# Selective scan in four blocks: the eighth x tile of the next block moves into the seventh turn, z two places later, and the turns are written out

## The chip, the cores and the metric

One core of a Trainium2 chip runs the whole program. The time is the device time of one execution in microseconds; lower is better. The engines are PE (TensorE, matrix products), DVE (VectorE), ACT (ScalarE), POOL (GpSimd) and SP (SyncE, which here only issues DMAs). Each engine works through its own list of instructions in order and waits on semaphores for the others.

## The reference

Two transformer layers on 2 x 1024 tokens of width 512: attention and a masked dense layer, then a selective scan and a layer with low-rank experts, with a layer norm before and after each. The change is in the scan layer:

```
proj = hidden_states @ in_proj_w ; x, z = split(proj)        # 1024 channels each
xc   = silu(conv4(x) + conv_b)                               # causal, 4 taps
ssm  = xc . x_proj_w ; dt_r, Bm, Cm = rmsnorm(32 | 16 | 16 rows of ssm)
dt   = softplus(dt_r . dt_proj_w + dt_bias)
h_t  = exp(dt_t * A) * h_{t-1} + dt_t * B_t * x_t            # 16 states per channel
y    = (sum_n h_t[n] * C_t[n] + D * xc) * silu(z) ; out = y . out_proj_w
```

## The kernel before

**Tiling.** The 2048 tokens are four blocks of 512 (`NB`, index `k`, 0 to 3; `LAST` is 3), the 1024 channels eight tiles of 128 (`MT`, index `m`). A turn is one tile of one block, `T = k * MT + m`. Its 16 states (`NS`, index `n`) are the places of the turn: each engine's `turn` loops over the places, and what else has to be done is hung on a place with `if n == ...`. Blocks 0 and 1 are one sequence, 2 and 3 the other; inside a sequence the scans of the second block start from kept states.

**One place.** ACT makes `exp(dt * A)` into PSUM (L1791). DVE multiplies `u = dt * x` by the rows of B, two states at a time (`drive`, L2089), and scans (L2115); four of the 16 drives are POOL's (L1907). POOL multiplies the scanned states by the rows of C (L1919), PE sums the products in PSUM (`add_state`, L1518), and at place 3 of the next turn DVE gates that sum with `silu(z)` (`gate`, L1992). `u` is made by POOL (`take_u`, L1898) and copied to PSUM by ACT (`copy_u`, L1683) before the next turn's first drive.

**Beside the scan.** During block k the x tiles of block k+1 are made: PE multiplies the tokens by the weights at places 0 and 1 (`project_x`, L1379), ACT evicts (`take_x`, L1609 to L1613), DVE adds three taps (`tap`, L1976), and ACT applies the silu at place 2 of the next turn (`silus`, L1626). `count_x` (L1408) sums the x tiles into the 64 rows of dt, B and C. The turn's z is made at places 9 to 12 (`project_z`, L1398, `Z_LATE = 9`); its silu (L1621) follows in `silus`, between two loads of ACT's tables. `step_sizes` (PE, L1428), `softplus` (ACT, L1672 to L1676) and `steps` (DVE, L1984) make the next turn's dt.

**The end of a block.** In the eighth turn (`last`) x, z at places 3 to 6, both silus (place 10), the norm (`squares`, `mean_square`, `roots`, `rms`: L1638, L1413, L1643, L2079, places 10 to 13), the first step size of the next block (place 14) and, after place 15, its `u` follow one another. With the norm written, SP writes its rows to DRAM (L1296) and reads them back as eight broadcasts of 1 MB over all partitions (L1316), each when the rows of the block before are done with. SP's list for the eighth turn of block 2 has other loads ahead of that:

```python
if last and k == LAST - 1:
    load_y(0)
    base_weights()        # waits for s.pz, LAST * MT
if scans and from_on(k * MT + m, 1):
    store(k, m, par)
if last and px:
    broadcast(k + 1)
```

`base_weights` (L1256 to L1262) overwrites tokens that z still reads, so it waits for all z products up to the end of block 2.

**The last block.** Beside the scan of block 3 the layers behind it run for the first eight token tiles (`out_beside`): output product, norms, gate product (`gate_low`, L1472, read by DVE in `pick`, L2026), base and expert products.

**Order.** Nothing plans at run time: the order is what the lists say. `turns` runs turns 0 to 2 written out, turns 3 to 6 in a counted loop of two passes of two turns (waits then compare with registers), and turn 7 written out; in the last block all are written out.

Of the kernel before, what the change touches and what calls it, by code (L numbers as in the profile page):

```python
# [20 lines left out]
P = 128  # L21
# [5 lines left out]
BLK = 512  # L27
# [947 lines left out]
Z_LATE = 9  # L975
# [56 lines left out]
def scan_stage(nc, ctx, ps, keep, work, xnT, room, weights_in, w_in, bc, x2_out, y_out, w_tail, w_gate_low, base_b, w_up, expert_ids, out):  # L1032
# [21 lines left out]
    with ExitStack() as mem:  # L1054
# [11 lines left out]
        xc = sb("xc", [P, MT, BLK])  # L1066
        sz = sb("sz", [P, BLK])
# [126 lines left out]
        with nc.Block() as block:  # L1194
            @block.sync
            def _(sp):
# [144 lines left out]
                for k in range(NB):  # L1341
                    turns(sp, k, turn)
# [16 lines left out]
            def _(pe):  # L1359
# [6 lines left out]
                def project_x(k, m, par, c, bank=PX):  # L1366

                    T = k * MT + m
                    if c == 0:
                        pe.wait_ge(wx[par], weights(k, m, par))  # L1370
                        if k >= 0:
                            pe.wait_ge(s.dts, T + 1)
                            if from_on(T, 1):
                                pe.wait_ge(s.zs, T)
                        else:
                            pe.wait_ge(i1.ev, TB)
                            if m >= 2:
                                px_read(m - 1)
                    mm = pe.matmul(ps[:, bank, :], wxr[:, par, c, :], xnT[:, c, (k + 1) * BLK:(k + 2) * BLK],  # L1379
                                   start=(c == 0), stop=(c == KC - 1))  # L1380
                    if c == KC - 1:
                        mm.then_inc(s.px, 1)

                def project_z(k, m, par, c):

                    T = k * MT + m
                    if c == 0:
                        pe.wait_ge(wz[par], weights_z(k, m, par))
                        if from_on(T, 1):
                            pe.wait_ge(s.zs, T)  # L1390
                        if k == LAST:
                            pe.wait_ge(s.dts, min(T + 2, NB * MT))
                            pe.wait_ge(o.ev, m)
                        elif kind(k, m)[4]:
                            px_read(T + MT + 1)
                        else:
                            pe.wait_ge(s.dts, T + 2)
                    mm = pe.matmul(ps[:, PX, :], wzr[:, par, c, :], xnT[:, c, k * BLK:(k + 1) * BLK],  # L1398
                                   start=(c == 0), stop=(c == KC - 1))
                    if c == KC - 1:  # L1400
                        mm.then_inc(s.pz, 1)

                def count_x(k, m, par):

                    pe.wait_ge(s.xc, (k + 1) * MT + m + 1)
                    pe.wait_ge(s.xw_sel, (k + 1) * MT + m + 1)
                    first, last = kind(k, m)[3:]
                    pe.matmul(ps[:, PXP, :], xw_one[:, par, :], tile(xc, m), start=first, stop=last).then_inc(s.xp, 1)  # L1408
# [103 lines left out]
                def turn(k, m, par):  # L1512
                    T = k * MT + m
                    scans, px, pz, first, last = kind(k, m)

                    def add_state(n):
                        pe.wait_ge(s.hc, T * NS + n + 1)
                        pe.matmul(ps[:, PY, :], keep.ident[:], hc[:, n % HC_RING, :],  # L1518
                                  start=False, stop=(n == NS - 1)).then_inc(s.ys, 1)

                    for n in range(NS):

                        if px and 2 * n < KC:
# [9 lines left out]
                        if px and n == 8 and not first:  # L1533
                            if isinstance(m, int) and m == 1:
                                pe.wait_ge(s.dt_in, k + 1)
                                pe.wait_ge(s.bc_sb, k + 1)
                            count_x(k, m - 1, 1 - par)
                        if last and px and n == 9:
                            count_x(k, m, par)
                        if last and px and n == 10:  # L1540
                            mean_square(k)
                        if last and px and n == 12:
                            step_sizes(T + 1, 0, True, px)
                        if scans and n == Y_LAG:

                            if from_on(T, 1):
                                pe.wait_ge(s.gate, T)
                            pe.wait_ge(s.skip_sel, T + 1)
                            pe.matmul(ps[:, PY, :], skip[:, par, :], tile(xc, m), start=True, stop=False).then_inc(s.skip, 1)
# [33 lines left out]
                for k in range(NB):  # L1583
                    turns(pe, k, turn)
# [14 lines left out]
            def _(act):  # L1599
# [23 lines left out]
                def silu_x(k, m, par):  # L1623

                    act.wait_ge(s.conv, TAPS * ((k + 1) * MT + m + 1))
                    act.activation(tile(xc, m), acc_of(k, m, par), ACT.Silu).then_inc(s.xc, 1)  # L1626
# [129 lines left out]
                def turn(k, m, par):  # L1756
                    T = k * MT + m
                    scans, px, pz, first, last = kind(k, m)
                    for n in range(NS):
                        if not first and n == 2:  # L1760
                            silus(k, m - 1, 1 - par)
                        if px and n == (5 if last else 6):
                            take_x(k, m, par)
                        if n == 5 and (scans and not last or last and px):
                            select(T + 1, 0 if last else m + 1, 1 - par)
                        if last and px and n == 10:
                            silus(k, m, par)
                        if scans and not last and n == 10:
                            softplus(T + 1)
                        if px and n == 5:  # L1770
# [11 lines left out]
                        if scans and first and n == 0:  # L1782
                            copy_u(T)
                        if scans and not last and n == NS - 1:
# [70 lines left out]
                for k in range(NB):  # L1855
                    turns(act, k, turn)
# [18 lines left out]
            def _(pool):  # L1875
# [15 lines left out]
                def take_u(q, m, par):  # L1891
# [6 lines left out]
                    pool.tensor_tensor(u_sb[:], dts[:, par, :], tile(xc, m), ALU.mult).then_inc(s.u, 1)  # L1898
# [10 lines left out]
                def turn(k, m, par):  # L1909
                    T = k * MT + m  # L1910
                    scans, px, pz, first, last = kind(k, m)
                    if scans:
                        for n in range(NS):
# [9 lines left out]
                            if not last and n == 11:  # L1923
                                take_u(T + 1, m + 1, 1 - par)
# [4 lines left out]
                    if last and px:  # L1929
                        take_u(T + 1, 0, 0)  # L1930
# [19 lines left out]
                for k in range(NB):  # L1950
                    turns(pool, k, turn)
# [7 lines left out]
            def _(dve):  # L1959
# [132 lines left out]
                def turn(k, m, par):  # L2092
# [3 lines left out]
                    for n in range(NS):  # L2096
# [22 lines left out]
                        if px and n == 0:  # L2119
# [12 lines left out]
                        if last and px and n == 14:  # L2132
# [74 lines left out]
                for k in range(NB):  # L2207
                    turns(dve, k, turn)
# [132 lines left out]
```

## Time and profile before

| | before |
|---|---|
| median of 3 runs (lowest to highest) | 2187.0 us (2183.96 to 2189.75) |
| profiled execution, device time | 2190.68 us |
| span of its trace | 2188.8 us |
| mean granted clock of TensorE | 0.951 |
| busy: PE, DVE, ACT, POOL | 1906.6, 1681.4, 1239.0, 989.5 us |
| DVE in the scan stage | 9 tenths or more in most slices |

The scan's four blocks run from about 1020 to 2040 us of the span; before it lie attention and the dense layer, behind it some 145 us for the remaining token tiles. In a row of windows there follow on the stretch its length and the busy times (with counts) of PE, PE's weight loads, DVE, ACT and POOL, then TensorE's granted clock as a share of full speed, the busy share of the DMA engines and their GB/s. In a timeline row x2 is the number of instructions merged; a matmul in float32 has two records.

### The profile page before, as it was taken

The page shows a single profiled execution, that of the slowest core. Times are in us where ns is not written, and L with a number is a line of the kernel's source. Part 1 is how long each engine was busy: PE and PEld are TensorE (multiplying, and loading weights), DVE is VectorE, ACT ScalarE, POOL GpSimd, SP SyncE. Part 2 cuts the span into 40 slices and gives each one's busy share as a digit, 9 for nine tenths or more (in the row PEclk, how much of TensorE's full clock was granted, in tenths as well). Part 3 has the DMA queues.
Part 4 walks back from the last instruction along what each step waited for, and adds up shares of the span by engine and source line. Part 5 has one row for each costly group of instructions (what it writes and reads, how often), then busy time and mean ns, then how long its engine had stood idle before and what let it go on. Part 6 is the DMA issues. An engine that isn't in the chain of part 4 may idle for free. (4 is left out here: it accounts for less than half of the span.)

```text
span 2188.8 us, 28318 instructions
## 1 busy us (share of the span) xinstructions
PE 1906.6 (87%) x7500; PEld 821.8 (38%) x7500; DVE 1681.4 (77%) x2483; ACT 1239.0 (57%) x2576; POOL 989.5 (45%) x775
## 2 busy tenths in 40 slices
PE   5899999999999879866888888887888888888895
PEld 2344444344444235432333333332333333333442
DVE  6678578567776337596999999998999889899532
ACT  2266565555665722156676656655776655666453
POOL 1000000000000011123999889997999887777321
PEclk9799999999999989987999989999999999999998
DMA  7244253351542232024100140005000341110400
GB/s 185 54 86 85 49 93 65 68 87 40 83 79 62 74 121 70 10 89 196 30 27 22 45 163 29 28 21 218 29 30 25 110 152 34 49 39 29 130 25 20
DMA packets 105520, 155.78 MB, mean 71 GB/s; under 512 B 15182, under 2 KB 69198, under 8 KB 101151
## 3 DMA queue, kind: packets, MB, share of 16 engines
q1 hardware_dynamic: 105375, 154.08, 26.8%
q8 instruction: 62, 1.02, 0.2%
q14 instruction: 83, 0.68, 0.1%
HBM read 119.47 MB, written 34.08 MB: 70 GB/s over the span
## 5 line engine op out<-in xcount | busy, mean ns | idle before, releaser
L1919 POOL TENSOR_TENSOR hc<-hs,work 128x512 f32<-128x512 f32 x512 | 672.9, 1332 | 143.0 <-DVE hs L2115 132.6
L1518 PE MATMUL ps<-hc,identity 128*128 128x512 f32 x1024 | 523.7, 624 | 26.2 <-POOL hc L1919 23.6
L1791 ACT ACTIVATE ps<-dts,na 128x512 f32<-128x512 f32 x512 | 345.6, 683 | 173.6 <-DVE hs L2115 172.5
L531 ACT ACTIVATE probs<-ps 128x512 f32<-128x512 f32 (+1 forms) x608 | 316.6, 577 | 223.4 <-PE ps L421 135.0
L2115 DVE TENSOR_TENSOR_SCAN hs<-ps,state,dbx 128x512 f32<-128x512 f32 x256 | 318.4, 1270 | 18.1 <-ACT ps L1791 15.9
L2115 DVE TENSOR_TENSOR_SCAN hs<-ps,dbx 128x512 f32<-128x512 f32 x256 | 304.4, 1210 | 20.2 <-ACT state L1754 9.3
L721 POOL TENSOR_TENSOR t_sin<-q_swap,cos_sin 128x512 f32<-128x512 f32 x32 | 41.6, 1301 | 601.3 <-DVE q_swap L608 601.3
L1518 PEld LDWEIGHTS ps<-hc,identity 128*128 128x128 f32 x1024 | 191.3, 197 | 320.5 <-issue 171.5
L645 DVE TENSOR_REDUCE mx<-ps 128x1 f32<-128x512 f32 (+3 forms) x432 | 271.4, 666 | 35.4 <-PE ps L385 19.4
L2089 DVE TENSOR_TENSOR dbx<-ps,work 128x1024 f32<-128x1024 f32 x192 | 230.9, 1203 | 12.0 <-ACT ps L1683 12.0
L385 PE MATMUL ps<-k,q 96*128 96x512 bf16 (+3 forms) x768 | 228.3, 337 | 9.2 <-DVE mx L645 5.5
L645 DVE TENSOR_REDUCE nm<-ps 128x1 f32<-128x384 f32 (+3 forms) x176 | 105.9, 640 | 157.4 <-PE ps L388 156.1
L418 PE MATMUL ps<-q,k 99*128 99x512 bf16 (+3 forms) x768 | 211.7, 329 | 15.3 <-ACT probs L531 5.0
L352 PE MATMUL ps<-tokens,weights 128*128 128x512 f32 (+1 forms) x384 | 203.5, 623 | 10.1 <-ACT q_raw L483 6.5
L1398 PE MATMUL ps<-tokens,weights 128*128 128x512 f32 x256 | 141.5, 636 | 50.8 <-DVE dts L1984 50.8
L432 PE MATMUL ps<-probs,va 128*32 128x512 f32 (+3 forms) x1536 | 159.9, 499 | 5.4 <-ACT probs L531 4.9
L1907 POOL TENSOR_TENSOR dbx<-u_sb,work 128x512 f32<-128x512 f32 x128 | 162.6, 1270 | 0.0
L385 PEld LDWEIGHTS ps<-k,q 96*128 96x128 bf16 x768 | 74.6, 98 | 166.3 <-DVE mx L645 91.9
L891 POOL TENSOR_TENSOR work<-x_sb,up 128x512 f32<-128x512 f32 x16 | 20.2, 1265 | 237.4 <-DVE up L924 237.4
L1379 PE MATMUL ps<-tokens,weights 128*128 128x512 f32 x256 | 121.6, 622 | 3.9 <-DVE dts L1984 1.9
L418 PEld LDWEIGHTS ps<-q,k 99*128 99x128 bf16 x768 | 72.9, 98 | 117.2 <-ACT probs L531 64.0
L388 PE MATMUL ps<-mask_b,ident_b 128*128 128x128 bf16 x512 | 101.9, 225 | 0.8 <-issue 0.8
(215 smaller groups left out, 2487.7 us busy)
## 6 DMA issues: line engine op xcount, KB each, us to landing
work<-bc_d SPq DMA_DIRECT2D x32, 1024.0 KB, 13.4
weights<-in_w_in SPq DMA_DIRECT2D x64, 256.0 KB, 2.7
split_parts<-parts SPq DMA_DIRECT2D x32, 384.0 KB, 5.3
k<-split_parts SPq DMA_DIRECT2D x96, 128.0 KB, 4.5
q<-split_parts SPq DMA_DIRECT2D x96, 128.0 KB, 4.4
y_d<-yo SPq DMA_DIRECT2D x32, 256.0 KB, 2.1
weights<-in_w_qkv SPq DMA_DIRECT2D x8, 768.0 KB, 4.5
probs<-in_L_attn_x SPq DMA_DIRECT2D x4, 1024.0 KB, 12.2
```

What stands on the lines that cost most here:

```text
L352: mm = pe.matmul(pr_ps, w3[:, par, w, k, :], xnT[:, k, tokens(base, tb)], start=(k == 0), stop=(k == KC - 1))
L385: mm = pe.matmul(bank[:, y * w:y * w + w], q6[0:QK, head, i * P:i * P + P], k6[0:QK, head, BLK * p:BLK * p + w], start=True, stop=not diag)
L418: mm = pe.matmul(slot[:, y * w:y * w + w], k6[:, head, j * P:j * P + P], q6[:, head, hi - w:hi], start=True, stop=not diag)
L432: mm = pe.matmul(o_ps[VW * h:VW * h + VW, lo:hi], va[:, j, VW * h:VW * h + VW], probs[:, j % 2, h, lo:hi], start=(j == 0), stop=(n in COPY ...
L531: act.activation(probs[:, j % 2, h:h + heads, hi - w:hi], st_ps[u % SLOTS][:, 0:heads * w].rearrange("p (x n) -> p x n", x=heads), ACT.Exp ...
L645: dve.tensor_reduce(out, bank[:, 0:heads * w].rearrange("p (x n) -> p x n", x=heads), AX.X, ALU.max, negate=True).then_inc(a.max_rd, 1)
L1518: pe.matmul(ps[:, PY, :], keep.ident[:], hc[:, n % HC_RING, :], start=False, stop=(n == NS - 1)).then_inc(s.ys, 1)
L1791: act.activation(ps[:, PDA + DA_SLOT[n], :], dts[:, par, :], ACT.Exp, scale=col(na, m, n)).then_inc(s.da, 1)
L1907: pool.tensor_tensor(dbx[:, n % RING, :], u_sb[:], bcb[:, n, :], ALU.mult).then_inc(s.dbp, 1)
L1919: pool.tensor_tensor(hc[:, n % HC_RING, :], hs[:, n % RING, :], bcb[:, NS + n, :], ALU.mult).then_inc(s.hc, 1)
L2089: dve.tensor_tensor(dbx[:, n % RING:n % RING + 2, :], u.unsqueeze(1).broadcast_to([P, 2, BLK]), bcb[:, n:n + 2, :], ALU.mult).then_inc(s.d ...
L2115: dve.tensor_tensor_scan(hs[:, n % RING, :], ps[:, PDA + DA_SLOT[n], :], dbx[:, n % RING, :], 0.0 if zero_start else col(state, m, n), ALU ...
```

## The change

- `turns` has no loop any more: all eight turns of each block are written out.
- The eighth x tile is made in the seventh turn, beside the seventh: product at places 6 and 7 into another PSUM bank (`PZ`), eviction at place 12, taps at places 13 to 15. Its silu stands with the seventh tile's, at place 3 of the eighth turn. As block k still reads its own eighth tile then, a second buffer `xc_more` takes turns with it (`xc_of`).
- In the eighth turn the counts move to place 1, the norm's mean to 4, squares to 6, roots to 9, `rms` (both) to 8, the step size's product to 8, softplus to 13 and `steps` to 12. `u` follows the POOL product of place 12 and is copied by ACT at place 15, not at place 0 of the next turn. The silu of the eighth z moves to place 2 of the next block's first turn.
- z is made at places 11 to 14 in every turn (`Z_LATE = 11`), in the eighth too, which had it at 3 to 6.
- SP's lists stay as they were.

```diff
-Z_LATE = 9
+Z_LATE = 11
+        xc_more = sb("xc_more", [P, BLK])
+        def xc_of(k, m):
+            return xc_more[:] if m == MT - 1 and k % 2 else xc[:, m, :]
-        def turns(eng, k, turn):
-            if k == LAST:
-                for m in range(MT):
-                    turn(k, m, m % 2)
-                return
-            apart = 3
-            for m in range(apart):
-                turn(k, m, m % 2)
-            with eng.Fori(0, (MT - 1 - apart) // 2) as i:
-                for step in range(2):
-                    turn(k, i * 2 + (apart + step), (apart + step) % 2)
-            turn(k, MT - 1, 1)
+        def turns(k, turn):
+            for m in range(MT):
+                turn(k, m, m % 2)
...
# PE, turn
-                        if px and 2 * n < KC:
+                        if px and not last and 2 * n < KC:
                             project_x(k, m, par, 2 * n)
                             project_x(k, m, par, 2 * n + 1)
-                        c = n - (KC - 1 if last and px else Z_LATE)
+                        if px and m == MT - 2 and 6 <= n < 6 + KC // 2:
+                            for c in range(2 * n - 12, 2 * n - 10):
+                                project_x(k, MT - 1, 1, c, PZ)
+                        c = n - Z_LATE
-                        if last and px and n == 9:
-                            count_x(k, m, par)
-                        if last and px and n == 10:
+                        if last and px and n == 1:
+                            count_x(k, MT - 2, 0)
+                            count_x(k, MT - 1, 1)
+                        if last and px and n == 4:
+                            pe.wait_ge(s.zs, T)
                             mean_square(k)
-                        if last and px and n == 12:
+                        if last and px and n == 8:
                             step_sizes(T + 1, 0, True, px)
...
# ACT, silus and turn
-                    if k < LAST:
+                    if k < LAST and m < MT - 1:
                         act.wait_ge(s.skip, T + 1)
                         act.wait_ge(s.u, T + 1)
                         silu_x(k, m, par)
+                    if k < LAST and m == MT - 2:
+                        silu_x(k, MT - 1, 1)
-                        if not first and n == 2:
-                            silus(k, m - 1, 1 - par)
-                        if px and n == (5 if last else 6):
+                        if n == (3 if last else 2) and T:
+                            silus(*divmod(T - 1, MT), 1 - par)
+                        if px and not last and n == 6:
                             take_x(k, m, par)
+                        if px and m == MT - 2 and n == 12:
+                            take_x(k, MT - 1, 1, PZ)
+                            select_x(k, MT - 1, 1)
-                        if last and px and n == 10:
-                            silus(k, m, par)
-                        if last and px and n == 11:
+                        if last and px and n == 6:
                             squares(k)
+                        if last and px and n == 9:
+                            roots(k)
                         if last and px and n == 13:
-                            roots(k)
-                        if last and px and n == 15:
                             ...
                             softplus(T + 1)
-                        if scans and not last and n == NS - 1:
+                        if n == NS - 1 and T + 1 < NB * MT:
                             copy_u(T + 1)
...
# POOL, turn
-                            if not last and n == 11:
-                                take_u(T + 1, m + 1, 1 - par)
+                            if n == (12 if last else 11) and T + 1 < NB * MT:
+                                take_u(T + 1, (m + 1) % MT, 1 - par)
-                    if last and px:
-                        take_u(T + 1, 0, 0)
...
# DVE, turn
+                        if px and m == MT - 2 and n == 10:
+                            head(k, MT - 1, 1)
-                        at = 6 if last else 7
-                        if px and at <= n < at + CONV - 1:
-                            tap(k, m, par, n - at)
+                        if px and not last and 7 <= n < 7 + CONV - 1:
+                            tap(k, m, par, n - 7)
+                        if px and m == MT - 2 and n >= NS - TAPS:
+                            tap(k, MT - 1, 1, n - (NS - TAPS))
-                        if last and px and n == 11:
+                        if last and px and n == 8:
                             rms(k, RK, NX, bcT, s.bc_out, 16 * (k + 1), s.bc_sb)
+                            rms(k, 0, RK, dtT, s.dtm, (k + 1) * MT, s.dt_in)
                         if last and px and n == 12:
-                            rms(k, 0, RK, dtT, s.dtm, (k + 1) * MT, s.dt_in)
-                        if last and px and n == 14:
                             steps(T + 1, 0)
```

## Rows read from the trace of the kernel before

**Rows 1.** DVE's waits, 1020 to 2030 us: total us, times, longest.

```profile
DVE hs L2115 <- ACT ps L1791: 24.3, 27, 4.0
DVE dbx L2089 <- ACT ps L1683: 12.0, 4, 3.3
```

**Rows 2.** Windows from step size to step size: straight turn, loop turn, first loop turn.

```profile
1558.50:1587.35 28.85, 24.95 (x54) 9.51 (x54) 28.12 (x29) 20.28 (x47) 27.31 (x22) 1.00 0.09 28
...
1646.07:1675.59 29.52, 26.10 (x54) 10.36 (x54) 28.12 (x29) 20.31 (x47) 27.27 (x22) 0.94 0.10 27
...
1100.66:1129.84 29.18, 26.04 (x54) 10.41 (x54) 28.10 (x29) 20.38 (x47) 27.28 (x22) 0.94 0.10 28
```

**Rows 3.** DVE's timeline, eighth turn of block 0: start, us, operation, [idle before <-releaser].

```profile
1248.67 2.41 DVE L2115 TENSOR_TENSOR_SCAN hs<-ps,dbx 128x512 f32<-128x512 f32 x2 [2.28 <-ACT ps L1791]
1251.83 0.74 DVE L2079 SCALAR_TENSOR_TENSOR bcT<-ps,nw,keep_rows 32x512 f32<-32x512 f32 x1 [0.75 <-ACT keep_rows L1645]
...
1262.89 1.23 DVE L2089 TENSOR_TENSOR dbx<-ps,work 128x1024 f32<-128x1024 f32 x1 [3.29 <-ACT ps L1683]
```

**Rows 4.** Timeline of ACT, then POOL, same eighth turn.

```profile
1244.23 1.28 ACT L1626 ACT_TABLE_LOAD   x1 [4.72 <-DVE acc L1976]
...
1262.20 0.60 ACT L1683 ACTIVATE ps<-u_sb 128x512 f32<-128x512 f32 x1 [3.75 <-POOL u_sb L1898]
...
1260.90 1.26 POOL L1898 TENSOR_TENSOR u_sb<-dts,xc 128x512 f32<-128x512 f32 x1
```

**Rows 5.** Timeline of DVE, ACT, POOL and PE where a straight turn begins.

```profile
1565.90 1.20 DVE L2089 TENSOR_TENSOR dbx<-ps,work 128x1024 f32<-128x1024 f32 x1
...
1571.30 2.34 DVE L2115 TENSOR_TENSOR_SCAN hs<-ps,dbx 128x512 f32<-128x512 f32 x2 [0.64 <-ACT ps L1791]
...
1568.69 0.58 ACT L1621 ACTIVATE sz<-ps 128x512 f32<-128x512 f32 x1
...
1559.76 2.50 POOL L1919 TENSOR_TENSOR hc<-hs,work 128x512 f32<-128x512 f32 x2
1562.22 1.27 POOL L1898 TENSOR_TENSOR u_sb<-dts,xc 128x512 f32<-128x512 f32 x1
1563.44 6.32 POOL L1919 TENSOR_TENSOR hc<-hs,work 128x512 f32<-128x512 f32 x5
...
1569.42 3.66 PE L1379 MATMUL ps<-tokens,weights 128*128 128x512 f32 x8
```

**Rows 6.** PE's wait before z: all 21; one; and the granted clock around it.

```profile
PE ps L1398 <- DVE dts L1984: 50.8, 21, 2.6
...
1588.15 1.10 PE L1398 MATMUL ps<-tokens,weights 128*128 128x512 f32 x2 [2.46 <-DVE dts L1984]
...
1588.00:1589.00 1.00, 0.85 (x2) 0.49 (x3) 1.00 (x2) 0.27 (x2) 1.00 (x2) 1.00 0.00 0
...
1590.00:1591.00 1.00, 1.00 (x2) 0.34 (x1) 1.00 (x2) 0.00 (x0) 1.00 (x1) 0.50 0.00 0
```

**Rows 7.** Timeline of PE, ACT and DVE at a turn's end in the last block.

```profile
1928.11 1.12 PE L1518 MATMUL ps<-hc,identity 128*128 128x512 f32 x2 [1.33 <-POOL hc L1919]
...
1932.11 1.28 ACT L1621 ACT_TABLE_LOAD   x1
...
1938.71 1.28 DVE L2115 TENSOR_TENSOR_SCAN hs<-ps,state,dbx 128x512 f32<-128x512 f32 x1 [0.57 <-ACT ps L1791]
```

**Rows 8.** SP's timeline before block 3; a window of the DMAs; landing of the broadcasts.

```profile
1730.95 1.77 SPq L1260 DMA_DIRECT2D tokens<-in_w_tail  x4
...
1739.65 0.34 SPq L1296 DMA_DIRECT2D bc_d<-bcT  x1
1741.29 3.42 SPq L1316 DMA_DIRECT2D work<-bc_d  x7
...
1737.00:1738.00 1.00, 0.41 (x1) 0.00 (x0) 1.00 (x1) 1.00 (x3) 0.98 (x1) 1.00 0.31 104
...
DMA to landing us min/median/max: 6.4/13.5/17.2
```

More of the change, by code:

```diff
@@ L1341, in _ @@
                 for k in range(NB):
-                    turns(sp, k, turn)
+                    turns(k, turn)
                 sp.wait_ge(s.dbx, NB * MT * (NS - NPD))
@@ L1370, in project_x @@
                         pe.wait_ge(wx[par], weights(k, m, par))
-                        if k >= 0:
+                        if k >= 0 and bank == PX:
                             pe.wait_ge(s.dts, T + 1)
@@ L1374, in project_x @@
                                 pe.wait_ge(s.zs, T)
+                        elif k >= 0:
+                            px_read(T + MT - 1)
                         else:
@@ L1393, in project_z @@
                             pe.wait_ge(o.ev, m)
-                        elif kind(k, m)[4]:
-                            px_read(T + MT + 1)
                         else:
@@ L1407, in count_x @@
                     first, last = kind(k, m)[3:]
-                    pe.matmul(ps[:, PXP, :], xw_one[:, par, :], tile(xc, m), start=first, stop=last).then_inc(s.xp, 1)
+                    pe.matmul(ps[:, PXP, :], xw_one[:, par, :], xc_of(k + 1, m), start=first, stop=last).then_inc(s.xp, 1)
                 def mean_square(k):
@@ L1532, in turn @@
                             step_sizes(T + 1, 1 - par, False, px)
-                        if px and n == 8 and not first:
-                            if isinstance(m, int) and m == 1:
+                        if px and n == 8 and not first and not last:
+                            if m == 1:
                                 pe.wait_ge(s.dt_in, k + 1)
@@ L1548, in turn @@
                             pe.wait_ge(s.skip_sel, T + 1)
-                            pe.matmul(ps[:, PY, :], skip[:, par, :], tile(xc, m), start=True, stop=False).then_inc(s.skip, 1)
+                            pe.matmul(ps[:, PY, :], skip[:, par, :], xc_of(k, m), start=True, stop=False).then_inc(s.skip, 1)
                             for late in range(Y_LAG):
@@ L1583, in _ @@
                 for k in range(NB):
-                    turns(pe, k, turn)
+                    turns(k, turn)
                 for i in range(WITH_SCAN, NT + 2):
@@ L1625, in silu_x @@
                     act.wait_ge(s.conv, TAPS * ((k + 1) * MT + m + 1))
-                    act.activation(tile(xc, m), acc_of(k, m, par), ACT.Silu).then_inc(s.xc, 1)
+                    act.activation(xc_of(k + 1, m), acc_of(k, m, par), ACT.Silu).then_inc(s.xc, 1)
                 def select_x(k, m, par):
@@ L1781, in turn @@
                             out_beside(m, n)
-                        if scans and first and n == 0:
+                        if n == 0 and T == 0:
                             copy_u(T)
-                        if scans and not last and n == NS - 1:
+                        if n == NS - 1 and T + 1 < NB * MT:
                             copy_u(T + 1)
@@ L1855, in _ @@
                 for k in range(NB):
-                    turns(act, k, turn)
+                    turns(k, turn)
                 silus(LAST, MT - 1, 1)
@@ L1897, in take_u @@
                         pool.wait_ge(s.dbp, q * NPD)
-                    pool.tensor_tensor(u_sb[:], dts[:, par, :], tile(xc, m), ALU.mult).then_inc(s.u, 1)
+                    pool.tensor_tensor(u_sb[:], dts[:, par, :], xc_of(q // MT, m), ALU.mult).then_inc(s.u, 1)
                 def drive(k, m, T, n):
@@ L1950, in _ @@
                 for k in range(NB):
-                    turns(pool, k, turn)
+                    turns(k, turn)
                 for i in range(WITH_SCAN, NT + 3):
@@ L2118, in turn @@
                             out_beside(m, n)
-                        if px and n == 0:
+                        if px and not last and n == 0:
                             head(k, m, par)
+                        if px and m == MT - 2 and n == 10:
+                            head(k, MT - 1, 1)
                         if scans and n == 3 and from_on(T, 1):
                             gate(T - 1, 1 - par)
-                        at = 6 if last else 7
-                        if px and at <= n < at + CONV - 1:
-                            tap(k, m, par, n - at)
+                        if px and not last and 7 <= n < 7 + CONV - 1:
+                            tap(k, m, par, n - 7)
+                        if px and m == MT - 2 and n >= NS - TAPS:
+                            tap(k, MT - 1, 1, n - (NS - TAPS))
                         if scans and not last and n == 10:
                             steps(T + 1, 1 - par)
-                        if last and px and n == 11:
+                        if last and px and n == 8:
                             rms(k, RK, NX, bcT, s.bc_out, 16 * (k + 1), s.bc_sb)
+                            rms(k, 0, RK, dtT, s.dtm, (k + 1) * MT, s.dt_in)
                         if last and px and n == 12:
-                            rms(k, 0, RK, dtT, s.dtm, (k + 1) * MT, s.dt_in)
-                        if last and px and n == 14:
                             steps(T + 1, 0)
@@ L2207, in _ @@
                 for k in range(NB):
-                    turns(dve, k, turn)
+                    turns(k, turn)
                 stats_second(WITH_SCAN - 1)
```

2 lines of the change are left out of this document (1 added, 1 removed).

## The prediction

> **What bounds the kernel now.** The busy times of the whole span come first, but they are means over stages, and the change touches only the scan stage, some 1,000 us of four blocks. So DVE's waits in that stage come next: it waits little, and most of it has two causes, ACT's exponentials (24.3 us) and the copy of u (12.0 us) [rows 1]. In blocks 0 to 2 DVE's own list therefore sets the pace: from one step size to the next 28.85 us pass in a turn written out straight, with 28.1 us of DVE busy [rows 2]. POOL (27.3 us) and PE (25 us) are close behind. DVE's timeline around a block's end shows where the rest goes: three idles of 2.28, 0.75 and 3.29 us in one eighth turn [rows 3]. ACT and POOL tell their causes: ACT sits at the two silus until the eighth x tile's taps are done, and u is made only after the last product of the turn, then copied [rows 4].
>
> **The loop goes.** Turns 3 to 6 of blocks 0 to 2 ran in a counted loop; now all are written out. The work is the same. A loop turn takes 29.53 us where a straight one takes 28.85, DVE busy alike at 28.1; the first loop turn of a block takes 29.18 [rows 2]. So a block gives back 0.33 + 3 x 0.67 = 2.3 us, and three blocks 7.0 us. Bounds: 6.0 to 7.5, as block 1's turns scatter. The Trainium skill (Advanced Engine Details and Errata, Control Flow Timing) gives 51 ns for a branch and 108 ns for one with a compare. Were that all that leaves, six loop passes would give an estimated 1.0 us and the sum 6.0 us more; the trace's 0.67 us a turn disagrees.
>
> **Block ends 0 to 1 and 1 to 2.** In the eighth turn the idles of 2.28 us (silus) and 0.75 us (norm) and the 3.29 us for u go [rows 3]. The three taps only change turns, and the two norm products stay. ACT's silus at place 3 hold DVE for 0.15 instead of 0.64 us at place 2 (four of ACT's operations more, but DVE is a tap and a scan later), and a 0.26 us loop stall goes: 2.28 + 0.75 + 3.29 + 0.5 + 0.3 = 7.1 us. New is this: u is now made after the product of place 12, not 11, and ACT copies it ahead of the exponential of place 15. From the end of scan 9 POOL does six operations of 1.25 us (product 9, dbx 13, products 10 to 12, u), 7.5 us, then copy 0.6 and exponential 0.67, with 0.2 of handover 8.9 us. DVE comes to scan 15 after five scans of 1.14, two of its other operations (1.2 and 0.6): 7.5 us. So it waits 1.4 us, a stall that no row of before shows; from a normal turn, where the same chain is just in time, to this sum it is 0 to 1.4. I take 1.4. The silu of z at place 2 of the next block finds its product ready then, 0 to 0.4 us more. Gain 5.5 us an end, 11.0 for two (8 to 13).
>
> The row broadcasts don't take the gain back there. They start when the norm is written, now at place 8, some 13 us (seven scans, two drives, a norm product, a step size, the 1.4 us) ahead of the next block's first drive; the first lands 6.4 us after its issue [rows 8].
>
> **Block end 2 to 3.** SP works in order, and here its list has `base_weights()` ahead of `broadcast(k + 1)`. It waits for z product 24, that is, the eighth turn's z. Before, that was made at places 3 to 6; now at 11 to 14, and behind the step sizes of place 12. The norm is early, its broadcast isn't. Four z products and three sums between them take 7 x 0.86 + 0.16 = 6.2 us (four such products stand there with 3.66 us [rows 5]) after the step size, which is 0.4 us after the turn's last scan ends. From that product P: the base loads take until the DMA engines drain, 6.4 us in the trace (issue 1730.95, engines running out in 1737 to 1738) [rows 8]; the 64 KB write then 0.6, and the first broadcast 6.4. Its landing is P + 13.4, or 13.8 us after the last scan, where before the drive came 3.4 us after it. Were the write not held up, it would be the issues (3.3), 1.64 and 6.4: P + 11.3. I take 13.4, as all of them are on one queue. The turn itself ends 7.1 - 3.3 - 1.4 = 2.4 us earlier. So this end costs 13.8 - 3.4 - 2.4 = 8.0 us (5.5 to 10), instead of a gain of 5.5.
>
> The Trainium skill (DMA: Bandwidth & Descriptors, Queues, rings and completion order) says that each DMA engine takes descriptors in ring order. By that the write is behind the weights, and 13.4 holds; without it 11.3 would, 2 us less in the sum. No row of before has the two together.
>
> **z two places later, blocks 0 to 2.** PE waited for the step size ahead of z in 21 turns, 50.8 us in all [rows 6]. That wait hid nothing on DVE's path, so removing it brings nothing. What counts is when z's last product is there: ACT starts the silu of z 2.8 us after the last scan (1565.9 to 1568.69), and the exponential behind its table load already holds DVE 0.64 us [rows 5]. Any lateness is paid in full. New order from the rows of one turn: POOL's product 10 ends 1561.0; PE adds it until 1561.95; then z, sum 11, z until 1564.5; product 12 is there at 1564.7, after u; sum 12, z, sum 13, z: 1568.2, and 0.16 for the tail. That is 2.5 us after the scan, 0.3 in time. But TensorE has two levels: after such a wait the granted clock fell from 1.00 to 0.50 (2.4 to 1.2 GHz) in the stretch behind the wait [rows 6], and the run from first to last z took 7.7 to 7.9 us instead of 6.2 in nine of the 21 turns. The new order has waits for products 9 and 10 (1.9 and 1.4 us) where it had one of 2.46, so I assume as many. Then 1.45 us are lost, 0.25 of it in the wait for product 12: z is 0.85 us late, at 43% of 18 turns (the seventh and eighth have room): 18 x 0.43 x 0.8 = 6.2 us. Bounds: 0 (no slow run) to 15 (each).
>
> **z two places later, block 3.** PE waits for POOL's product 12 until 1928.11 [rows 7]. Before, z was over then; now sum 12, z, a base product, sum 13 and the last z follow: 1928.1 + 5 x 0.86 + 0.16, about 1932.65. ACT began its table load at 1932.11 without a wait, and the chain behind it (silu, table, exponential, second norm) ends in DVE's idle of 0.57 us at 1938.71. So 0.55 us a turn, seven turns: 3.8 us (0 to 6). PE's end of the last turn moves by 1.05 us; some 0.5 of it counts, as the last gate waits for PE.
>
> **The seventh turn's extra work** is costed at nothing: four x products (3.4 us) go into PE's waits for POOL and the step size; ACT's four evictions and the copy of x weights (1.9 us) go between the exponentials of places 11 and 12, where ACT is idle, though by my reckoning with only 0.15 us to spare. Without that cover it would be up to 1.9 us at each of three ends.
>
> **Sum.** -7.0 - 11.0 + 8.0 + 6.2 + 3.8 + 0.5 = +0.5 us against the profiled execution's 2190.68 us, which is 3.7 above the median of the runs shown. Carried to the median: 2187.0 + 0.5, some 2188 us.
>
> **The rivals.** z is in time everywhere: with no late silu 10.0 us of cost go, 2178 us. For it: 12 of 21 turns ran at full clock, and the room is positive there. Against: nine didn't.
> SP isn't held at the last block end, or the wait there is covered: 8.0 + 5.5 us less, 2174. Against it is the order of SP's list.
> Slower: z is late in all 18 turns, as PE's clock falls in each; the place is ACT's silu of z at place 2, the point 2.8 us after the last scan, the price 0.85 us a turn: 18 x 0.85 - 6.2 = 9 us more, 2197. For it: two waits in a row where there was one.
> The eighth turn's stall only moves: u, copied ahead of the last exponential, and the early norm hold DVE as long as before: 11.0 us more, 2199.
> The written-out turns run no faster than the loop's, because the 0.67 us has another cause than the loop: 7.0 us more, 2195. Against it is that straight and loop turns differ at the same DVE busy time. The Trainium skill's branch times (same page and section) come near this case.
>
> **How the numbers follow.** A difference under 0.3% (6.6 us) can't be told from none. Forecast 2188: 0.46 (its own range 2181 to 2194). z in time: 0.20. SP not held: 0.05. z late in all: 0.13. Stall moves: 0.06. No gain from the loop: 0.06. Several small gains at once, 2180 and less: 0.04. Faster is 0.20 + 0.05 + 0.04 = 0.29, same 0.46, slower 0.25. The range leaves out the 2174 and 2199 cases and the outer part of the third rival: 2176 to 2197.
>
> **What the profile would show.** Right: all turns of blocks 0 to 2 near 28.9 us (29.5 with a carried state); no idle over 1.5 us in the eighth turns; at the third block end DVE's first drive waiting some 14 us for a broadcast, with SP's write of the norm behind the base loads; DVE idle at place 2 mostly 0.6, in some turns 1.4 us. The prediction is wrong if that long wait isn't there, if the idle at place 2 is the same in all turns, or if the last block's turns grow by more than 1 us.

## The result, and the profile after

The changed kernel takes 2196.34 us (median of five runs, 2193.76 to 2199.09), the kernel before 2187.0. The ratio is 1.0034, with a 95% interval of 1.0021 to 1.0048: slower by some 7 us (9 by the medians). The prediction was 2188, with 2176 to 2197 as its range. The time lies inside, but at its upper end and above the 2181 to 2194 of the likeliest case, where the prediction had put another one.

The trace of after belongs to an execution of 2193.76 us, span 2191.4. That is the lowest of its runs, where the trace of before stands above the median of its own. So this pair is only 3 us apart, and the sizes below were also timed by experiments. DVE's waits, the whole scan stage (total us, times, longest):

```profile
DVE hs L2117 <- ACT ps L1795: 39.8, 36, 3.8
DVE dbx L2091 <- DMA work<-bc_d: 13.3, 1, 13.3
DVE logit L2028 <- PE ps L1468: 6.0, 7, 0.9
...
DVE dbx L2091 <- ACT ps L1686: 2.1, 1, 2.1
```

Against [rows 1], the wait for the copy of u has shrunk from 12.0 to 2.1 us. But the wait for ACT's exponentials has grown from 24.3 to 39.8, and a single wait of 13.3 us for a broadcast is new.

Where the exponentials are late shows in DVE's timeline, two ordinary turns of block 2 and then its end:

```profile
1570.36 2.34 DVE L2117 TENSOR_TENSOR_SCAN hs<-ps,dbx 128x512 f32<-128x512 f32 x2 [1.92 <-ACT ps L1795]
...
1599.19 1.22 DVE L2117 TENSOR_TENSOR_SCAN hs<-ps,dbx 128x512 f32<-128x512 f32 x1 [0.64 <-ACT ps L1795]
...
1743.27 1.22 DVE L2117 TENSOR_TENSOR_SCAN hs<-ps,dbx 128x512 f32<-128x512 f32 x1 [1.45 <-ACT ps L1795]
1757.81 1.23 DVE L2091 TENSOR_TENSOR dbx<-ps,work 128x1024 f32<-128x1024 f32 x1 [13.32 <-DMA work<-bc_d]
```

The first row is place 2 of a late turn: 1.92 us of idle where [rows 5] has 0.64. The second is an in-time turn, a repeat of [rows 5]. The third is the new stall at scan 15 of an eighth turn, the fourth the first drive of block 3. ACT's rows for the same two turns say who is late: at the silu of z it waits for PE's z product in the one and for nothing in the other.

```profile
1567.73 0.60 ACT L1622 ACTIVATE sz<-ps 128x512 f32<-128x512 f32 x1 [1.17 <-PE ps L1394]
...
1596.57 0.58 ACT L1622 ACTIVATE sz<-ps 128x512 f32<-128x512 f32 x1
```

PE's rows ahead of these two silus, late turn first. Both have the same two waits for POOL, 1.77 and 1.33 us; but behind them the z product takes 1.92 us in the one and 1.02 in the other.

```profile
1556.40 1.12 PE L1514 MATMUL ps<-hc,identity 128*128 128x512 f32 x2 [1.77 <-POOL hc L1923]
1558.86 1.62 PE L1514 MATMUL ps<-hc,identity 128*128 128x512 f32 x2 [1.33 <-POOL hc L1923]
1560.27 1.92 PE L1394 MATMUL ps<-tokens,weights 128*128 128x512 f32 x2
...
1586.53 1.13 PE L1514 MATMUL ps<-hc,identity 128*128 128x512 f32 x2 [1.77 <-POOL hc L1923]
1588.98 1.12 PE L1514 MATMUL ps<-hc,identity 128*128 128x512 f32 x2 [1.33 <-POOL hc L1923]
1589.94 1.02 PE L1394 MATMUL ps<-tokens,weights 128*128 128x512 f32 x2
```

The granted clock of the same stretches (columns as in [rows 2]) is the difference: 0.50, that is 1.2 GHz, behind the waits of the late turn, and 1.00, 2.4 GHz, in the other. The last three rows are whole turns from step size to step size: two late ones and one in time.

```profile
1558.00:1559.00 1.00, 0.14 (x1) 0.14 (x2) 1.00 (x2) 0.81 (x2) 1.00 (x2) 1.00 0.00 0
...
1560.00:1561.00 1.00, 1.00 (x2) 0.34 (x1) 1.00 (x2) 0.00 (x0) 1.00 (x2) 0.50 0.00 0
...
1590.00:1591.00 1.00, 1.00 (x4) 0.52 (x3) 1.00 (x2) 0.00 (x0) 1.00 (x2) 1.00 0.00 0
...
1526.31:1556.28 29.97, 26.25 (x54) 10.32 (x54) 28.09 (x28) 20.39 (x47) 27.35 (x22) 0.94 0.08 26
1556.28:1586.41 30.13, 26.39 (x54) 10.27 (x54) 28.12 (x29) 20.39 (x47) 27.39 (x22) 0.94 0.09 27
1586.41:1615.23 28.82, 24.94 (x54) 9.60 (x54) 28.09 (x28) 20.27 (x47) 27.26 (x22) 1.00 0.09 27
```

This holds without exception for the 18 ordinary turns (those that begin at the second to the seventh step size of blocks 0 to 2): the twelve that take 29.8 us or more (30.6 in block 1) have a mean clock of 0.90 or 0.94, and the six at 28.8 (29.5) have 1.00. Their sum is 536.7 us, where 18 turns without lateness take 522.7 (six of 28.8 in each even block, six of 29.5 in block 1): 14.0 us.

The block end 2 to 3 in SP's timeline, the write in the view of the DMA issues (KB each, us from issue to landing), and SP's wait:

```profile
1745.53 1.76 SPq L1256 DMA_DIRECT2D tokens<-in_w_tail  x4
...
1749.10 0.32 SPq L1292 DMA_DIRECT2D bc_d<-bcT  x1
1753.45 4.79 SPq L1312 DMA_DIRECT2D work<-bc_d  x8
```

```profile
bc_d<-bcT SPq DMA_DIRECT2D x1, 64.0 KB, 4.3
```

```profile
SPq L1256 <- PE ps L1394: 30.4, 1, 30.4
```

SP stood at the base loads until z product 24. They go out at 1745.53, the write of the norm behind them lands after 4.3 us, and the first broadcast goes out at 1753.45 and releases DVE 4.4 us later.

In the last block the forecast was wrong in sign. Three turns of before, then two of after, in rows as [rows 2]:

```profile
1805.02:1843.31 38.29, 34.48 (x84) 15.11 (x83) 34.62 (x46) 23.26 (x44) 27.89 (x23) 0.96 0.14 42
1843.31:1880.48 37.17, 32.85 (x84) 14.44 (x83) 34.64 (x45) 23.10 (x44) 29.24 (x25) 1.00 0.13 42
1880.48:1918.77 38.29, 34.49 (x84) 15.09 (x83) 34.62 (x46) 23.27 (x44) 27.87 (x23) 0.96 0.14 42
```

```profile
1849.20:1885.70 36.50, 32.64 (x84) 14.49 (x83) 33.96 (x45) 23.16 (x44) 28.57 (x24) 1.00 0.15 44
1885.70:1922.20 36.50, 32.65 (x84) 14.50 (x83) 33.96 (x45) 23.18 (x44) 28.55 (x24) 1.00 0.14 44
```

Before, turns alternate between 38.3 and 37.2 us, and the long ones have the lower clock. After, all but the block's first (31.55 us in both) take 36.5 at full clock. PE's waits for the gate (product of skip) show where they differ; in a long turn of before, with the clock behind it:

```profile
1903.25 1.86 PE L1549 MATMUL ps<-xc,skip 128*128 128x512 f32 x2 [2.50 <-DVE yo L1992]
```

```profile
1904.00:1905.00 1.00, 1.00 (x3) 0.43 (x2) 1.00 (x2) 0.97 (x3) 0.53 (x1) 0.50 0.79 262
```

and after:

```profile
1908.49 1.12 PE L1550 MATMUL ps<-xc,skip 128*128 128x512 f32 x2 [1.37 <-DVE yo L1994]
```

```profile
1909.00:1910.00 1.00, 1.00 (x4) 0.50 (x3) 1.00 (x2) 0.97 (x3) 0.30 (x1) 1.00 0.71 238
```

The product that waits for the gate starts 22.8 us behind the step size in both. With z's products made later, PE comes to it 1.1 us later and waits 1.37 us instead of 2.50. The short turns of before have the same wait of 2.50 us without a fall; behind the shorter wait none is seen. So the clock stays up, the logits come on time (DVE's waits for them 6.0 us instead of 11.0), and the block is 6.6 us shorter (its step sizes' distances sum to 214.2 instead of 220.8).

### The profile page after: what moved, and what is told of

It is laid out like the page before. It is cut to its first block and busy times, and to the rows that moved or that the text cites. A ratio compares the mean times of both kernels' runs of the same rounds, so it can differ in the third digit from the quotient of the medians.

```text
span 2191.4 us, 26587 instructions
## 1 busy us (share of the span) xinstructions
PE 1904.8 (87%) x7500; PEld 820.1 (37%) x7500; DVE 1678.5 (77%) x2483; ACT 1239.4 (57%) x2576; POOL 990.5 (45%) x775
## 5 line engine op out<-in xcount | busy, mean ns | idle before, releaser
L2091 DVE TENSOR_TENSOR dbx<-ps,work 128x1024 f32<-128x1024 f32 x192 | 230.9, 1203 | 15.5 <-DMA work<-bc_d 13.3
## 6 DMA issues: line engine op xcount, KB each, us to landing
probs<-in_L_attn_x SPq DMA_DIRECT2D x4, 1024.0 KB, 12.3
```

The lines of the kernel that those rows point to most:

```text
L2091: dve.tensor_tensor(dbx[:, n % RING:n % RING + 2, :], u.unsqueeze(1).broadcast_to([P, 2, BLK]), bcb[:, n:n + 2, :], ALU.mult).then_inc(s.d ...
```

## Experiments

All were timed beside the kernel before, which took 2187 to 2189 us. "Turn" is the time from step size to step size.

**The loop alone.** The kernel before, its turns written out, nothing else.

```diff
-            apart = 3
-            for m in range(apart):
+            for m in range(MT):
                 turn(k, m, m % 2)
-            with eng.Fori(0, (MT - 1 - apart) // 2) as i:
...
```

> The kernel before with its turns written out and nothing else changed. If the counted loop is what made turns 3 to 6 slower, every turn of blocks 0 and 2 takes 28.85 us from step size to step size, none 29.5, and the time falls by 7.0 us (6 to 7.5) to some 2180. If the 0.67 us a turn has another cause, the turns keep 29.5 us and the time stays within 1 us of before.

2184.2 us, ratio 0.9975 (0.9966 to 0.9985), so some 5.5 us less. All ordinary turns take 28.8 us, or 29.5 in block 1; the block ends are as before. The loop's passes did cost what the windows of [rows 2] show.

**The loop and z.** The same, with z two places later as well.

```diff
-Z_LATE = 9
+Z_LATE = 11
```

> The kernel before, turns written out, and z at places 11 to 14 instead of 9 to 12 in all turns but the eighth ones of blocks 0 to 2. Theory: z's last product comes too late for ACT's silu in about two of three turns, as in the changed kernel, where DVE's idle at place 2 grew by 14.0 us over blocks 0 to 2; and the last block's turns become 36.5 us each instead of 37.2 and 38.3, some 7 us less. So against the kernel with only the loop gone: 14 - 7 = 7 us more, about the time of before (2187). Rival: the lateness belongs to the crowded seventh turn and the new order at the block's end; then the idle at place 2 stays 0.64 us and the time is 7 us below the one with only the loop gone.

2192.44 us, ratio 1.0017 (1.0007 to 1.0027). Against the run before it, z's new places cost 8 us, though the last block's turns fall to 36.5 us here too. Eleven of the 18 ordinary turns are late, by 17 us in all, in part others than in the changed kernel. So both the late turns and the last block's gain come with z's places alone.

**z back in blocks 0 to 2.** The changed kernel, with z at places 9 to 12 in the ordinary turns of those blocks.

```diff
-                        c = n - Z_LATE
+                        c = n - (Z_LATE if last or k == LAST else 9)
```

> The changed kernel with z back at places 9 to 12 in the ordinary turns of blocks 0 to 2; eighth turns and the last block as changed. Theory: DVE's idle at place 2 goes back to 0.64 us (0.37 with a carried state) in all of them, 14 us less than the changed kernel: 2182. Rival: the lateness comes from PE's other work; then a part of the idle stays and less than 7 us are gained.

2179.21 us, ratio 0.9961 (0.9947 to 0.9976): by the ratios some 16 us less than the changed kernel. No ordinary turn is late, and yet the clock still falls, in eleven of the 18. Two neighbours:

```profile
1603.47:1632.29 28.82, 26.08 (x54) 10.33 (x54) 28.09 (x29) 20.38 (x47) 27.27 (x22) 0.94 0.09 28
1632.29:1661.13 28.84, 24.95 (x54) 9.51 (x54) 28.11 (x29) 20.27 (x47) 27.27 (x22) 1.00 0.09 28
```

So the fall isn't special to z's late place: here it follows one wait of some 2.46 us. With z two places earlier the slow stretch has room behind it, and costs nothing.

**The broadcast first.** The changed kernel, with the base loads behind the broadcast in SP's list.

```diff
                     if last and k == LAST - 1:
                         load_y(0)
-                        base_weights()
...
                     if last and px:
                         broadcast(k + 1)
+                    if last and k == LAST - 1:
+                        base_weights()
```

> The changed kernel with SP's base loads behind the row broadcasts in the eighth turn of block 2. Theory: DVE's wait of 13.3 us for the first broadcast of block 3 goes, and this end looks like the other two: 13 us less, 2183; the base loads still come in time for their first use a turn later. Rival: the wait only moves to the gate product or the base product of the last block, as their weights land late; then less than 7 us are gained and PE waits for those loads in block 3's second turn.

2177.17 us, ratio 0.9948 (0.9935 to 0.9962). SP writes the norm 12 us before the turn's last scan (1746.93), and DVE waits for no broadcast. The end 2 to 3 (two turns) falls from 77.0 to 61.1 us, by 15.9 where 13 were expected: in the changed kernel a wait of 3.82 us for ACT's exponential follows in block 3's first turn, and here it is 1.21. The base loads come in time, as PE waits for none of them in block 3.

```profile
1735.17 0.32 SPq L1293 DMA_DIRECT2D bc_d<-bcT  x1
1736.81 13.04 SPq L1313 DMA_DIRECT2D work<-bc_d  x8
1749.91 1.85 SPq L1257 DMA_DIRECT2D tokens<-in_w_tail  x4
```

**Both edits.**

> The changed kernel with both single edits: z at places 9 to 12 in the ordinary turns of blocks 0 to 2, and the base loads behind the broadcast in SP's list. If the late z and the held broadcast are two independent costs, their single gains add: 2196.3 - 17.1 - 19.2 = 2160 us, and with the trace's own sums (14.0 for z, 13.8 for the broadcast less the next wait) not above 2168; ordinary turns 28.8 and 29.5 us, no wait for a broadcast. Rival: the two hide each other, or one of the gains is run-to-run scatter: not below 2172 us.

2160.75 us, ratio 0.9875 (0.9861 to 0.989), which is what the two single gains add up to (0.0072 and 0.0085 below the changed kernel's 1.0033). This is the fastest version found, 1.25% ahead of the kernel before.

**z back in the last block too.** Both edits, and:

```diff
-                        c = n - (Z_LATE if last or k == LAST else 9)
+                        c = n - (Z_LATE if last and k < LAST else 9)
```

> The kernel of the run with both edits, and z at places 9 to 12 in the last block too. Theory: the last block gained because z's late place fills a gap in which TensorE's clock fell in every second turn. Then its turns alternate 37.2 and 38.3 us again, with DVE's waits at the logit of 2.56 and 0.86 us, and the time is 6 to 7 us above the run with both edits. Rival: the last block's turns of 36.5 us come from another part of the change (the blocks before it, a buffer, the first turn's silu); then they stay 36.5 us and the time is the same within 2 us.

2169.87 us, ratio 0.991 (0.9897 to 0.9923): 9 us above the run with both edits, where 6 to 7 were expected. The long turns are back, with the low clock in them:

```profile
1783.03:1821.32 38.29, 34.49 (x85) 15.32 (x84) 34.87 (x46) 23.26 (x44) 27.88 (x23) 0.96 0.14 42
1821.32:1858.49 37.17, 32.60 (x83) 14.24 (x82) 34.63 (x45) 23.10 (x43) 29.22 (x25) 1.00 0.15 43
1858.49:1895.01 36.52, 32.72 (x84) 14.51 (x83) 33.98 (x46) 23.18 (x44) 28.58 (x24) 1.00 0.14 43
```

PE waits 2.50 us for the gate in all three, and in the third the clock doesn't fall: what picks the turns isn't shown here either. In the nine traces with z at 11 to 14 in this block no such turn is long. DVE waits 10.7 us for the logits again, instead of 6.0. The last block, to its last gate, explains 6.2 us of the 9 in the traces; the rest lies in the block ends, which this edit doesn't touch and which scatter by about 1 us each.

**One product more.** The changed kernel with a superfluous z product (the first of the four once more) at place 10, the last argument makes it a group of its own (`start` and `stop`), and the product of place 11 overwrites it: 21 more products, in the first seven turns of blocks 0 to 2.

```diff
-                def project_z(k, m, par, c):
+                def project_z(k, m, par, c, drop=False):
...
-                                   start=(c == 0), stop=(c == KC - 1))
+                                   start=(c == 0), stop=(drop or c == KC - 1))
...
+                        if pz and not last and k < LAST and n == Z_LATE - 1:
+                            project_z(k, m, par, 0, True)
```

> The changed kernel with one more z product (its result is dropped) at place 10 of the ordinary turns of blocks 0 to 2, between PE's two waits for POOL. Theory: z is late because the clock falls to 0.50 behind the two waits. Then the granted clock stays 1.00 there, the z run takes 6.4 us in nearly all turns, DVE's idle at place 2 is 0.64 us, and the time falls by 8 to 14 us against the changed kernel, to 2182 to 2188. Rival: z is late because of its order behind POOL's products 11 to 13; then twelve of 18 turns stay late by 1 us or more, and the time stays at 2196, or grows by the added product to some 2200.

2178.78 us, ratio 0.996 (0.9948 to 0.9972): more work on PE, and 16 us less than the changed kernel (12 by the 18 turns of the two traces, where 8 to 14 were expected). The product divides the two waits, and fourteen of the 18 turns run at a mean clock of 1.00; the other four are late by only half a us.

```profile
1575.12 1.13 PE L1514 MATMUL ps<-hc,identity 128*128 128x512 f32 x2 [1.77 <-POOL hc L1925]
1576.08 1.02 PE L1394 MATMUL ps<-tokens,weights 128*128 128x512 f32 x2
1577.58 1.13 PE L1514 MATMUL ps<-hc,identity 128*128 128x512 f32 x2 [0.48 <-POOL hc L1925]
```

**The first product earlier.** The changed kernel, no work added; z at places 10, 12, 13 and 14.

```diff
+                        if not last and k < LAST:
+                            c = {10: 0, 12: 1, 13: 2, 14: 3}.get(n, -1)
```

> The changed kernel with only the first of the four z products of an ordinary turn of blocks 0 to 2 at place 10; the others stay at 12, 13 and 14, so the last one is no earlier in the list, and no work is added. Theory (the clock falls behind two waits in a row): one product between the two waits is enough, as in the run with the dropped product; the turns fall to 28.8 and 29.5 us and the time to 2180 us, within 4. Rival (the dropped product helped in another way, by its own added work after the waits): twelve of 18 turns stay late, 2195 us.

2179.57 us, ratio 0.9963 (0.995 to 0.9977). No ordinary turn is late, though z's last product has its old place 14, and 17 of the 18 turns run at a mean clock of 1.00.

```profile
1544.21 1.13 PE L1514 MATMUL ps<-hc,identity 128*128 128x512 f32 x2 [1.77 <-POOL hc L1925]
1545.18 1.02 PE L1394 MATMUL ps<-tokens,weights 128*128 128x512 f32 x2
1546.67 2.35 PE L1514 MATMUL ps<-hc,identity 128*128 128x512 f32 x4 [0.47 <-POOL hc L1925]
```

PE has one product less to make behind the second wait here. But the six in-time turns of the changed kernel have all four products there, and are in time at full clock. So in this order it is the clock's fall that makes z late, not place 14 alone.

**The changed kernel again.**

> The changed kernel once more on this chip. By its first timed runs 2196 us, 9 us above the kernel before; by the pair of traces only 3 us above. Either way the same pattern of late turns: twelve of 18, and a wait of 13 us for the first broadcast of block 3; if the lateness is chance, other turns are late.

2194.92 us, ratio 1.0032 (1.002 to 1.0044). The same twelve turns are late in this trace, by the same times within 0.1 us but for one (30.7 for 30.1), and the first drive of block 3 waits 13.7 us. But the run with the broadcast first has the same blocks 0 and 1, and other turns of these are late in its trace, some by more (31.3 us in block 0). What picks the turns isn't shown.

**u one place earlier at the block ends.** Both edits, and:

```diff
-                            if n == (12 if last else 11) and T + 1 < NB * MT:
+                            if n == 11 and T + 1 < NB * MT:
```

> The kernel with both edits (2160.75 us), and in the eighth turn POOL makes u after the product of place 11 instead of 12; nothing else moves. The prediction's sum for the eighth turn puts DVE's wait of 1.4 us at scan 15 down to u being one product of POOL late. By that it goes (1.44 us to 0.2 or less at each of three ends): 4 us less, some 2157. Rival: u then waits for the step size of place 12 and product 12 is late in its place, so that z, which waits for its sum, and the silu behind it take the time back: 2160 to 2162.

2160.91 us, ratio 0.9881 (0.9866 to 0.9896): no gain. DVE's stall at scan 15 did go (1.45, 1.16 and 1.44 us to 0.25 or less), so the sum for u was right. But the three block ends are longer by 0.7 to 1.3 us before that. At the first end DVE waits 2.09 us for the norm instead of 0.78; PE stood at the gate for 2.87 us (2.86 in the run with both edits), and behind that the clock was low for some 6.8 us, where in the run with both edits it was 3.4. DVE, PE and the clock, first end:

```profile
1241.55 0.74 DVE L2082 SCALAR_TENSOR_TENSOR bcT<-ps,nw,keep_rows 32x512 f32<-32x512 f32 x1 [2.09 <-ACT keep_rows L1647]
```

```profile
1231.67 2.07 PE L1551 MATMUL ps<-xc,skip 128*128 128x512 f32 x2 [2.87 <-DVE yo L1995]
```

```profile
1235.00:1236.00 1.00, 1.00 (x2) 0.34 (x1) 1.00 (x1) 0.81 (x2) 0.99 (x2) 0.50 0.00 0
```

Neither theory had that. It doesn't need u to move: the run with z back in the last block too, with u at its old place, has the same wait for the norm at its third end.

```profile
1717.01 0.74 DVE L2082 SCALAR_TENSOR_TENSOR bcT<-ps,nw,keep_rows 32x512 f32<-32x512 f32 x1 [2.06 <-ACT keep_rows L1647]
```

At the second end these two runs wait alike for the norm (1.71 us here, 1.78 there), and the end takes 61.8 us here and 62.7 there. So the earlier u seems to be worth some 0.9 us an end, and in this trace the clock took it back. By the timed runs it isn't shown.

## Why the prediction was right or wrong

- **The loop: right.** -7.0 predicted; the trace of the run with the loop alone undone gives -7.0 over the 18 turns, its timed runs -5.5. The estimate from the branch figures of the Trainium skill (Advanced Engine Details and Errata, Control Flow Timing) was 1.0.
- **Block ends 0 to 1 and 1 to 2: right, a little small.** -4.5 and -4.9 us by the traces instead of -5.5 each. The forecast stall of 1.4 us at scan 15 is there in all three eighth turns (1.46, 1.16 and 1.45). The idle for the norm, which the sum let go altogether, is still there in two of them (0.48 and 0.78 us).
- **Block end 2 to 3: right.** +8.7 us for +8.0. The wait of 13.3 us is as predicted, its parts a little different: z product 24 comes 1.0 us after the last scan (0.4 expected), and from the base loads to the drive 12.3 us pass (13.4 with the write held by the loads, 11.3 without). The write landed 7.9 us after the first of the loads went out, where the held case has 7.0 and the other 4.9; it took 4.3 us behind the loads and 1.6 in the kernel before. So it was held, as the queue rule of the Trainium skill (DMA: Bandwidth & Descriptors, Queues, rings and completion order) that the prediction weighed would have it. The sum came out smaller because the first broadcast took 4.4 us and not 6.4.
- **z late in blocks 0 to 2: the mechanism right, the size wrong.** +14.0 for +6.2. The prediction named the fall to 0.50 behind the waits and put it at 43% of 18 turns and 0.8 us. It was 12 of 18 turns (67%) at 1.17 us each. The mis-sized step is "The new order has waits for products 9 and 10 (1.9 and 1.4 us) where it had one of 2.46, so I assume as many", and the price beside it. The count was one short from the start: in the trace of before ten runs of z took 7.7 us or more, not nine of 21. That two waits lower the clock more often than one isn't shown: it fell in 10 and 11 of the 18 turns behind the one wait (the loop alone; z back in blocks 0 to 2), and in 10 to 12 behind the two (the changed kernel twice, the loop and z, the broadcast first). These four traces lose 14 to 17 us by it, so the price varies too. The rival "z is late in all 18 turns" had this mechanism and nearly this total.
- **z late in the last block: wrong in sign.** -6.6 for +3.8. The step that failed is "0.55 us a turn, seven turns". (The sum there gives 1932.56, not 1932.65, so 0.45; that changes little.) It followed the last z through ACT's silu, at full clock, and left out what becomes of the gap that z leaves and the gap that it fills. DVE's waits for ACT in this block did grow, but by 1.5 us (9.7 to 11.2); PE's wait for the gate shrank by 1.1 us a turn, and the clock's fall behind it went. The run with z back in that block shows that it is z's place that does it; that it works by way of this wait is read from the traces and wasn't tried by itself. The last gate, +0.5 in the sum, was +1.1: DVE waits there 5.33 us for PE instead of 4.20.
- **The seventh turn's extra work: right** at nothing: with z on time the stretches that hold its products take 28.8 and 29.5 us like the rest, and where its eviction and taps lie, from place 11 of the seventh turn on, DVE has no idle over 0.25 us in the changed kernel's trace until the eighth turn's norm.

Without the last gate the terms add up to -0.3 us by the traces, where 0.0 was predicted, because two errors of about 8 and 10 us cancel; that the total came so near is luck. The timed runs give +7. The difference isn't located: the pair of traces is one execution each, and the scan begins at 1017.5 to 1022.1 us in the twelve traces, though nothing ahead of it differs. The two costs shown here are 34 us together as timed (2194.9 to 2160.75), and 30 by the scan's rows. So with both details mended the kernel is 27 us ahead of the one before, and the two details took 34 us from it.

## What to carry to other kernels

When work is moved on PE, look at the gap that it leaves and the gap that it fills, as well as at when the result is needed: a wait behind which the clock falls to half costs nothing where there is room, and a whole us in every turn that it hits where the chain is just in time. Here one product between two waits in a row kept the clock up in 14 and 17 of 18 turns. When a result comes earlier, read the list of the queue that carries it on: what stands ahead there, and waits for something that the same change made later, gives the gain away.

## What the runs showed of the hardware that wasn't expected

- A kernel with more products on PE, 21 in all, was 16 us faster, because PE's waits of 1.77 and 1.33 us became 1.77 and 0.48 and the granted clock stayed at 1.00 in 14 of 18 turns. Moving a product there, with no work added, gave as much.
- The same two waits (1.77 and 1.33 us, in block 1 1.83 and 1.33, at the same places) went with a fall of the clock in twelve turns and not in six, in the same turns in two executions of the changed kernel and in others with the broadcast first. In one of the twelve the clock had fallen behind the first wait already: the sum there took 2.07 us instead of 1.13.
